# The other tokens of the first attention group normalised by ScalarE, and one more pair of maxima ahead of the rotation

### What does this kernel compute?

```python
def _layernorm(x, axis=-1, eps=1e-05):
    m = jnp.mean(x, axis=axis, keepdims=True)
    v = jnp.var(x, axis=axis, keepdims=True)
    return (x - m) / jnp.sqrt(v + eps)
...
        q = (x @ Wq + bq).reshape(B, S, H, Dh).transpose(0, 2, 1, 3)
        k = (x @ Wk + bk).reshape(B, S, H, Dh).transpose(0, 2, 1, 3)
        v = (x @ Wv + bv).reshape(B, S, H, Dh).transpose(0, 2, 1, 3)
        rope = rotary_embedding(Dh, S)
        q = apply_rope(q, rope)
        k = apply_rope(k, rope)
        scores = jnp.einsum('bhqd,bhkd->bhqk', q, k) / math.sqrt(Dh)
        attn = jax.nn.softmax(scores, axis=-1)
```

### What does the change do?

The four tiles of other tokens are normalised on ScalarE as `rstd * x + shift`, where VectorE makes `shift = -mean * rstd` (four columns) after GpSimd's root. On TensorE and on VectorE, pair (0, 4) goes ahead of the key projection and of the rotation; it stood behind them.

```diff
+def norm_shift(dve, kept, h):
+
+    dve.wait_ge(kept.rstd_ready, h + 1)
+    dve.scalar_tensor_tensor(kept.att_shift[:, :], kept.att_mean_var[:, :, 0], -1.0, kept.att_rstd[:, :],
+                             ALU.mult, ALU.mult).then_inc(kept.norm_shift_ready, 1)
+
+
+def normalise_by_scale(act, kept, h):
+
+    act.wait_ge(kept.rstd_ready, h + 1)
+    act.wait_ge(kept.norm_shift_ready, 1)
+    for t in range(QT):
+        at = slice(h * OWN + t * P, h * OWN + (t + 1) * P)
+        act.activation(kept.xn[:, t, :], kept.x_all[:, at], ACT.Identity, bias=kept.att_shift[:, t:t + 1],
+                       scale=kept.att_rstd[:, t:t + 1]).then_inc(kept.xn_ready, 1)
...
-        start_slot = {("max", 0, 1): 1, ("max", 0, 2): 3, ("turn_xn",): 0, ("max", 0, 3): 1, ("project",): 3,
-                      ("max", 0, 4): 0, ("max", 0, 5): 1, ("place", 0): 3, ("place", 1): 2, ("max", 0, 6): 0, ("max", 0, 7): 1,
+        start_slot = {("max", 0, 1): 1, ("max", 0, 2): 3, ("turn_xn",): 0, ("max", 0, 3): 1, ("max", 0, 4): 0, ("project",): 3,
+                      ("max", 0, 5): 1, ("place", 0): 3, ("place", 1): 2, ("max", 0, 6): 0, ("max", 0, 7): 1,
...
             att_statistics(dve, kept, 1)
             start_maximum(0, 1)
-            att_normalise(dve, kept, 1)
+            norm_shift(dve, kept, 1)
             start_maximum(0, 2)
             start_maximum(0, 3)
+            start_maximum(0, 4)
             u = ("project",)
             rotate_high(dve, kept, KEY, 1, start_banks(u)[:, 0, :], start_banks(u)[:, 1, :],
                    [(key_made, 1), (pro_filled, start_place(u))], [(start_drained(u), start_count(u) - 1), (start_drained(u), start_count(u))])
-            for n in range(4, PAIRS_OF_MAX):
+            for n in range(5, PAIRS_OF_MAX):
                 start_maximum(0, n)
...
             act.activation(den_r[0:1, 0:1], kept.ones_row[0:1, 0:1], ACT.Exp).then_inc(exp_loaded, 1)
+            normalise_by_scale(act, kept, 1)
```

More of the change, by code:

```diff
@@ L167, in __init__ @@
         self.att_rstd = k.sb("att_rstd", [P, QT])
+        self.att_shift = k.sb("att_shift", [P, QT])
         self.high = [k.sb("high_q", [P, OWN], F32R), k.sb("high_k", [P, S], F32R)]
@@ L179, in __init__ @@
         self.rstd_ready = k.sem("rstd_ready")
+        self.norm_shift_ready = k.sem("norm_shift_ready")
         self.xn_ready = k.sem("xn_ready")
```

### What did one profiled run look like?

One profiled execution on the slowest core, in us unless ns is written; L12 is line 12 of the kernel. 1 busy time (PEld: TensorE's weight loads), 2 busy tenths in 40 slices (PEclk: granted clock), 3 DMA queues, 4 the chain that ended last, 5 costly groups with the idle time before them and its releaser, 6 DMA issues. The chain is left out here.

```text
span 295.5 us, 3936 instructions; the slowest of 8 cores (293.7 to 295.5 us)
## 1 busy us (share of the span) xinstructions
PE 281.5 (95%) x1313; PEld 189.7 (64%) x1313; DVE 228.0 (77%) x427; ACT 194.0 (66%) x296; POOL 42.4 (14%) x43
## 2 busy tenths in 40 slices
PE   7989999899999998899999999999989989999995
PEld 3757888688888876676545545455434567788873
DVE  4899799877878999999999897988620363767685
ACT  1589776787686643631766676676779616987771
POOL 4020071000100002893000010001010017100000
PEclk9799999999999999999999999999999999999999
DMA  5856915022112111022110111000000000052101
GB/s 142 226 140 98 318 46 171 20 71 71 37 38 35 42 42 24 10 34 34 28 42 0 19 24 47 2 0 10 0 2 9 2 1 0 14 186 53 35 1 35
DMA packets 14373, 15.61 MB, mean 53 GB/s; under 512 B 2130, under 2 KB 8954, under 8 KB 14226
## 3 DMA queue, kind: packets, MB, share of 16 engines
q1 hardware_dynamic: 14354, 15.37, 20.9%
HBM read 12.70 MB, written 0.31 MB: 44 GB/s over the span
## 5 line engine op out<-in xcount | busy, mean ns | idle before, releaser
L879 ACT ACTIVATE ffn_h<-ffn_h_ps,kept_b_col 128x512 f32<-128x512 f32 x96 | 61.1, 690 | 29.6 <-PE ffn_h_ps L103 24.2
L709 DVE TENSOR_TENSOR ffn_h_lo<-ffn_h,ffn_h_hi 128x1024 fp32r<-128x1024 f32 x48 | 58.4, 1222 | 21.1 <-ACT ffn_h_hi L885 21.0
L1500 ACT ACTIVATE kept_region<-attn_all_ps 128x512 f32<-128x512 f32 x96 | 50.5, 605 | 28.0 <-PE attn_all_ps L1616 27.7
L103 PE MATMUL ffn_h_ps<-kept_turned,kept_w_hi 128*128 128x512 f32 x192 | 65.3, 405 | 0.9 <-ACT ffn_h L879 0.8
L1356 DVE TENSOR_REDUCE kept_neg_max_part<-attn_all_ps 128x1 f32<-128x512 f32 x96 | 60.0, 682 | 7.1 <-PE attn_all_ps L1580 7.0
L885 ACT ACTIVATE ffn_h_hi<-ffn_h 128x1024 fp32r<-128x1024 f32 x48 | 50.9, 1064 | 1.0 <-PE ffn_y_ps L103 1.0
L103 PEld LDWEIGHTS ffn_h_ps<-kept_turned,kept_w_hi 128*128 128x128 f32 x192 | 36.6, 192 | 11.5 <-ACT ffn_h L879 2.4
L103 PE MATMUL ffn_y_ps<-ffn_h_hi,kept_w_hi 128*128 128x512 f32 x96 | 38.7, 403 | 1.3 <-DVE ffn_h_lo L709 1.2
L103 PE MATMUL ffn_y_ps<-ffn_h_lo,kept_w_hi 128*128 128x512 f32 x96 | 37.7, 393 | 0.0
L103 PE MATMUL ffn_h_ps<-kept_turned,kept_w_lo 128*128 128x512 f32 x96 | 37.5, 401 | 0.0
L103 PE MATMUL ffn_y_ps<-ffn_h_hi,kept_w_lo 128*128 128x512 f32 x96 | 37.5, 390 | 0.0
(11 more groups left out here) (184 smaller groups left out, 327.2 us busy)
## 6 DMA issues: line engine op xcount, KB each, us to landing
ffn_c_wide<-combine_weights SPq DMA_DIRECT2D x24, 256.0 KB, 3.8
kept_region<-in_W SPq DMA_DIRECT2D x16, 256.0 KB, 5.9
kept_rope<-in_rope SPq DMA_DIRECT2D x1, 1024.0 KB, 8.7
kept_x_all<-in_x SPq DMA_DIRECT2D x2, 256.0 KB, 5.5
kept_turned<-kept_high_k SPq DMA_DIRECT2D x24, 16.0 KB
kept_region<-in_W SPq DMA_DIRECT2D x1, 320.0 KB, 4.2
kept_first_query<-kept_high_q SPq DMA_DIRECT2D x4, 64.0 KB, 2.0
attn_query<-kept_high_q SPq DMA_DIRECT2D x4, 64.0 KB, 2.2
```

Of the source, the lines that this page charges most:

```text
L103: ins = pe.matmul(out, lhs[a], rhs[b], start=start and n == 0, stop=stop and n == len(pairs) - 1)
L709: dve.tensor_tensor(h_lo[:, i % 2, c], h[:, i % H_RING, c], h_hi[:, i % 2, c].bitcast(F32), ALU.subtract).then_inc(lo_ready, 1)
L879: act.activation(h[:, i % H_RING, c, :], h_ps[:, c, :], ACT.Gelu_apprx_tanh, bias=kept.b_col[:, e * HC + c:e * HC + c + 1]).then_inc(gelu_ ...
L1500: act.activation(prob[:, k % 2, pair * PAIR + n, :], s_bank(g * EXPS + PAIR * p + n), ACT.Exp, scale=SCALE).then_inc(exp_done, 1)
```

### How fast was the old version?

| What | Value |
|---|---|
| Time, median of 3 runs | 297.19 us (296.98 to 297.24) |
| The profiled execution's own time | 297.47 us |
| Its span, slowest core | 295.5 us |
| Spans of the 8 cores | 293.7 to 295.5 us |
| Mean granted TensorE clock, by core | 0.992 to 1.000 |
| Busy over the span | PE 95%, VectorE 77%, ScalarE 66%, GpSimd 14% |
| L209, add epsilon to four columns of variance, VectorE, at 116.17 us | 0.17 us |
| L215, root of the other tokens' variance, GpSimd, at 116.42 us | 1.01 us |
| L222, normalising one 128x128 tile, VectorE | 340 to 346 ns |
| Start of the first scores' exponentials (L1500) | 140.78 us |

### What was predicted before the run?

VectorE's queue up to its ten back-to-back reductions was taken to bound the kernel. Later tokens 0.3 us, plus one reduction 1.2, less about 0.2 covered wait, written as 1.2 us, gave 298.4 us, range 297.5 to 299.1.

### What happened to the run time?

Slower: a run takes 0.8% more time than it did.

The changed kernel takes 299.47 us (median of 12 runs), the kernel before 297.16 us in the same comparison: a ratio of 1.008, 95% interval 1.0068 to 1.0093. It is slower by 2.3 us; the prediction had 298.4 us, with a range up to 299.1. In some executions the cores of one die are slower at a lower granted clock, whatever the kernel; in the first four experiments these were cores 4 to 7 in every run, of the kernel before too, so that their numbers are those of cores 0 to 3.

A forecast was written before the change was run, and what follows sets the result against it.

The forecast's parts named there:

- VectorE's queue, with ten back-to-back reductions at its end: Start of attention: scores start after ten VectorE reductions from 126.35 us, so delaying these delays the end; new start near 127.6.
- the time freed on VectorE is lost in a wait for own pair (0, 3): Ahead of the rotation: VectorE stands idle 1.2 us until the fourth own pair is ready near 120.1 us.
- the normalised tokens come 0.3 us later: ScalarE's four activations, priced at 1.14 us, give the normalised tokens at about 118.9 us, not 118.58.
- one more reduction ahead of the rotation: On VectorE the fifth own pair is reduced before the rotation too, costing 1.2 us before the covered wait.
- 0.2 of covered wait: Ahead of the rotation: the added reduction covers about 0.2 us of wait, taken off the sum.
- the reduction taken away is missed during the placing: While TensorE places the rotated keys (2.09 us), VectorE has one pair left and idles about 1.5 us.
- The three terms: Start of attention: 0.3 us later tokens, plus 1.2 us for one reduction, less about 0.2 us covered wait; written as 1.2.
- The strongest rival: VectorE's queue alone sets the end, TensorE always feeds it: 0.9 us saved, 296.3 us; faster by over 0.2% had chance 0.07.

The follow-up runs named there:

- the first four experiments: Kernel before plus unused tensor, 295.05 us; change with padded shift, 295.93; kernel before with new order alone, 294.88; with ScalarE normalising alone, shift padded, 295.28; kernel before 294.05.

### Why was the prediction right about the direction and wrong about the size?

The measured outcome, 2.3 us slower, has two causes that add. The larger is at the start of attention: with ScalarE's normalising and the new order, but with no tensor moved, the kernel took 299.17 us for 297.72, and the rotated keys came 10.20 us after the other tokens' statistics instead of 8.77. The smaller was not foreseen: the new tensor of 16 bytes moved all tensors allocated behind it by 32 bytes. An unused tensor of that size, added to the kernel before and nothing else, lengthened the feed-forward stretches from 86.49 to 86.95 and from 57.79 to 58.02 us and attention from 96.95 to 97.13, and left the start of attention at 8.77. That is 0.9 us in all.

Point by point:

- That VectorE's queue, with ten back-to-back reductions at its end, sets the start of the scores: right. They took 11.58 us for 11.59 and began about 1.5 us later, and the stretch from the rotated keys to the first exponentials was that of before to 0.02 us in all kernels.
- That the time freed on VectorE is lost in a wait for own pair (0, 3), which TensorE has behind the transposes: right in kind. The wait was 1.83 us, not 1.2, mostly for the reason of the next point.
- That the normalised tokens come 0.3 us later: this term of the sum was too small. They came 0.8 us later. The price was taken from four activations of the same shape that read PSUM and took 1.14 us; the new ones read SBUF, with a scale per partition, and took 1.65 us. The views of the two tensors, before and after, show one of each:

```profile
L930 ACT ACTIVATE ffn_y_part<-ffn_y_ps,kept_b_col x4: 360/368/377, 112.0 to 112.8; 128x128 f32<-128x128 f32 x4
```

```profile
L267 ACT ACTIVATE kept_xn<-kept_x_all,kept_att_shift,kept_att_rstd x4: 478/480/494, 117.8 to 119.0; 128x128 f32<-128x128 f32 x4
```

  It is 480 ns for 368. No run tried the source in SBUF and the scale apart. (The Trainium skill, page "ScalarE: Activation LUTs", section "What ACT_TABLE_LOAD costs", has 186 ns and 0.833 ns for each element, and about 93 ns more for a bias or a scale that is given per partition. For 128 elements that is, as estimates, 386 ns with the bias alone and 479 ns with bias and scale; the trace has 368 and 480 ns, so by this the scale is most of the difference.) With the ScalarE part alone, the rotated keys came 0.78 us later, which is this term.
- That one more reduction ahead of the rotation costs 1.0 us (1.2 less 0.2 of covered wait): too large. With the new order alone, and VectorE normalising as before, it was 0.64 us. The rotation started 0.86 us later and then ran 0.21 us faster, because both halves of the projection were ready; the prediction had taken its 2.40 us over unchanged.
- That the reduction taken away is missed during the placing, with a wait of about 1.5 us: right, 1.62 us.
- The two wrong sizes nearly cancelled, which is luck: 1.2 us was forecast for this stretch and 1.44 measured. (The three terms, 0.3 plus 1.2 less 0.2, make 1.3, not the 1.2 that was written.)
- The step that failed, and put the time outside the range, is a silent one: the sum counted the start of attention alone and put everything else at nothing. What was left out is the 0.9 us of the moved tensors. The whole change with no tensor moved cost 1.45 us, where the range reached to 1.9 us over the kernel before; with the moved tensors it cost 2.3.
- The strongest rival, that VectorE's saved 0.9 us stays, fell: with the ScalarE part alone VectorE waited 1.83 us and the rotated keys were 0.78 us later.

What in the moved tensors costs the time is shown down to the instruction and no further. The matmuls that stream `h_hi` against `w_lo` went from 388 to 396 ns in the median with the 32-byte move, to 393 with 64 bytes and to 394 with 128 bytes, and were at 388 again with the whole change and nothing moved. From start to start, those that stream `turned`, which stays in all kernels, took 231.7 to 233.2 ns with `w_lo` and 232.3 to 233.0 with `w_hi`, with and without moves. Which property of the address counts is open: not the place modulo 128 bytes alone, since 128 bytes still cost 0.23 and 0.07 us in the feed-forward parts. It may be the place relative to the weights or to what other engines read and write at the time, or the moves of other tensors behind the new one, as all of them moved together; none of this was tried.

### What carries over to other kernels?

Taking work off the busiest engine helps only if its next operand is there. Follow the operand through the in-order queue of the engine that makes it before counting the saved time; here a pair of maxima stood behind transposes that were themselves waiting. Independent work that is moved from behind a handover to ahead of it delays the handover and opens the same gap behind it. And a new small tensor in the middle of the allocations is a change of its own: put it last, or reuse a dead one, and time an unused tensor of the same size as a control.

### What did the runs show of the hardware that was not expected?

- A move by 32 bytes of SBUF tensors, matmul operands among them, slowed 512-column matmuls by up to 5.3 ns from start to start (228.7 to 234.0 ns for `h_hi` with `w_lo`). The granted clock in the first feed-forward part was 1.00 in both. Over the kernel it was 0.9 us of 297. Moves by 64 and by 128 bytes gave 232.3 and 232.8 ns. The Trainium skill, page "SBUF — State Buffer", section "Door 1: The DMA port swizzle (why `[64,N]` ≈ `[32,N]`)", tells of lines of 16 bytes, where each access that crosses to a new line pays. All of these moves are multiples of 16 bytes with the same steps within a row, so by that rule the matmuls should take the same time; here the measurements differ from it, and they decide.
- It is rather the old place that was good: in the kernel before, `h_hi` with `w_lo` took 228.7 ns and `h_lo` with `w_hi` 229.7, and the other three kinds of feed-forward matmul 231.6 to 233.2; after any of the moves all five took 231.7 to 234.4 ns.
- The effect repeats to a few hundredths of a microsecond: the shortest first feed-forward stretch was 86.47 to 86.49 us in the three kernels whose tensors stayed, 86.71 to 86.80 in the three whose tensors moved by 64 or 128 bytes, and 86.95 to 86.97 in the two moved by 32 bytes.
- An activation of 128x128 took 368 ns with its source in PSUM and a bias, and 480 ns with its source in SBUF, a bias and a scale per partition.
